# Key-value product of a linear attention: one masked product over 128 rows, or two products over 64 rows each

## The diff under test

The masked value tile is one tile, multiplied by the plain mask column. The product of a pair of heads is taken for each batch alone, over its own 64 rows as contraction, 34 columns wide: batch 0 into the first of the tile's two PSUM banks, batch 1 into the second. The copies out of PSUM are as many and as large as before, with another stride. The split mask, its clearing and its two copies at the start fall away.

```diff
-        own_mask = sb("own_mask", [P, T, 2])
-        v2 = sb("v2", [P, TPG, PAIRS, 2, 2 * VH])
+        vm = sb("vm", [P, TPG, NH * VH])
...
             def key_values(l, i):
 
-                due(pe, v2_made, 2 * (TPG * l.n + i + 1))
+                due(pe, vm_made, TPG * l.n + i + 1)
...
                 for j in range(PAIRS):
-                    n = 4 * VH
-                    last = pe.matmul(bank((PAIR0, PAIR1)[i] + j // 4)[:, n * (j % 4):n * (j % 4) + n],
-                                     kp[:, i, j * P:j * P + P], v2[:, i, j].rearrange("p b e -> p (b e)"),
-                                     start=True, stop=True)
+                    n = 2 * VH
+                    for b in range(2):
+                        r = batch_rows(b)
+                        last = pe.matmul(bank((PAIR0, PAIR1)[i] + b)[:, n * j:n * j + n],
+                                         kp[r, i, j * P:j * P + P], vm[r, i, n * j:n * j + n], start=True, stop=True)
                 last.then_inc(kv_mm, 1)
...
                 due(act, kv_mm, TPG * l.n + i + 1)
-                src = two_banks((PAIR0, PAIR1)[i]).rearrange("p k (n e) -> p k n e", e=2 * VH)
-                dst = kv[:, i].rearrange("p (k j) b e -> p k (j b) e", k=2)
+                src = two_banks((PAIR0, PAIR1)[i]).rearrange("p b (j e) -> p b j e", e=2 * VH)
+                dst = kv[:, i].rearrange("p j b e -> p b j e")
                 for n in range(2):
                     f, e = slice(FD * n, FD * n + FD), slice(VH * n, VH * n + VH)
                     act.copy(dst[f, :, :, e], src[f, :, :, e]).then_inc(kv_evac, 1)
...
                         due(act, v0_evac, TPG * l.n + i + 1)
-                        for n in range(2):
-                            act.mul(v2[:, i, :, n, :], v0[:, i, :, :].rearrange("p (j h) e -> p j (h e)", h=2),
-                                    own_mask[:, bass.ds(TPG * l.n + i, 1), n:n + 1].rearrange("p a b -> p (a b)")
-                                    ).then_inc(v2_made, 1)
+                        act.mul(vm[:, i, :], v0[:, i, :, :].rearrange("p h e -> p (h e)"),
+                                keep["mask"][:, bass.ds(TPG * l.n + i, 1)]).then_inc(vm_made, 1)
...
-            dve.memset(own_mask[:, :, :], 0.0).then_inc(mask_cleared, 1)
-            dve.wait_ge(mask_cleared, 1)
-            for n in range(2):
-                dve.tensor_copy(own_mask[batch_rows(n), :, n], keep["mask"][batch_rows(n), :]).then_inc(made, 1)
```

More of the change, by code:

```diff
@@ L349, in front @@
         vq = kp[:, :, :].rearrange("p i f -> p (i f)").bitcast(BF16).rearrange("p (c k) -> p c k", c=KC)
-        mask_cleared = sem("mask_cleared")
         made = sem("made")
-        MADE, PADDED = 5, 2
+        MADE, PADDED = 3, 2
         ctx_turned, ctx_evac = map(sem, ("ctx_turned", "ctx_evac"))
@@ L359, in front @@
         vk_mm, v0_evac, k1_evac = map(sem, ("vk_mm", "v0_evac", "k1_evac"))
-        kp_mm, kp_evac, v2_made = map(sem, ("kp_mm", "kp_evac", "v2_made"))
+        kp_mm, kp_evac, vm_made = map(sem, ("kp_mm", "kp_evac", "vm_made"))
         qp_mm, qp_evac_a, qp_evac_d = map(sem, ("qp_mm", "qp_evac_a", "qp_evac_d"))
@@ L951, in step @@
                     moments(l.n, NORM_A, stat, aggr)
-                    due(dve, v2_made, 2 * TPG * l.n)
+                    due(dve, vm_made, TPG * l.n)
                     due(dve, k3_made, l.n)
```

## The program it belongs to

```python
q_prime = jax.nn.relu(jnp.einsum('bhnd,fd->bhnf', q, Wqf))      # FD = 64 features
k_prime = jax.nn.relu(jnp.einsum('bhnd,fd->bhnf', k, Wkf))
k_prime = k_prime * attention_mask[:, None, :, None]
kv = jnp.einsum('bhnf,bhne->bhfe', k_prime, v)                  # HD = 16 values a head
qkv = jnp.einsum('bhmf,bhfe->bhme', q_prime, kv)
k_sum = jnp.sum(k_prime, axis=2)
qk_sum = jnp.einsum('bhmf,bhf->bhm', q_prime, k_sum)[..., None]
out = qkv / (qk_sum + 1e-08)
```

## Where the time went without the edit

| what | value |
|---|---|
| median of 3 runs | 1031.55 us (1029.22 to 1035.63) |
| the profiled execution | 1028.98 us, its span 1027.3 us |
| busy: VectorE, TensorE, ScalarE, GpSimd | 876.7, 723.2, 716.9, 651.4 us |
| key-value product, TensorE, mean of one fp32 pass | 291 ns, 256 passes |
| granted clock over the run | 0.875 |

### Its profile

How to read it: one execution, slowest core, us unless ns; L and a number is a source line. 1 busy time by engine, 2 the same in 40 slices (tenths; PEclk the granted TensorE clock), 3 DMA queues, 4 the chain that set the end, 5 groups by cost and what they waited for, 6 DMA issues and landing times.

```text
span 1027.3 us, 22147 instructions
## 1 busy us (share of the span) xinstructions
PE 723.2 (70%) x7479; PEld 450.2 (44%) x7573; DVE 876.7 (85%) x1638; ACT 716.9 (70%) x774; POOL 651.4 (63%) x637
## 2 busy tenths in 40 slices
PE   5788888897543666666666766667667667666798
PEld 4677767776330223323323333323333233234797
DVE  1868888888645999999999999999999999996433
ACT  3465555554123999899899899898898898896220
POOL 3323323332110899889899899898898898899100
PEclk9999999996655888888899888898898898898799
DMA  7322243332317676776565565565665665656511
GB/s 252 66 40 54 50 75 77 71 67 53 41 20 185 114 124 115 115 120 119 112 123 113 113 123 111 114 123 109 117 123 109 116 121 109 117 109 117 63 41 42
DMA packets 358217, 102.33 MB, mean 100 GB/s; under 512 B 345607, under 2 KB 356125, under 8 KB 358173
## 3 DMA queue, kind: packets, MB, share of 16 engines
q1 hardware_dynamic: 357968, 101.76, 51.3%
q10 hardware_dynamic: 204, 0.02, 0.0%
HBM read 12.34 MB, written 2.10 MB: 14 GB/s over the span
## 4 chain that ended last, share of the span: by engine, by line
DVE 31%; issue 29%; PE 6%; DVEq 1%; POOL 0%; DMA 0%; SPq 0%; POOLq 0%; ACT 0%
DVE s_score L1625 18%; DVE s_score L1633 11%; PE ps L1313 2%; PE ps L1272 1%; PE ps L1576 1%; PE ps L1323 1%; PE ps L1599 1%; PE ps L1297 1%; DVE qT L1413 0%; DVEq L1623 0%; DMA qT<-x_all 0%; DVE qT L1399 0%; DVE s_stats L1403 0%; POOL s_rstd L1456 0%; DVE s_rz L1640 0%
## 5 line engine op out<-in xcount | busy, mean ns | idle before, releaser
L1672 ACT ACTIVATE s_prob<-s_score,s_bias,sq_tile 128x2048 uint8<-128x2048 f32 x256 | 536.0, 2094 | 61.5 <-POOL s_bias L1690 57.3
L1699 POOL TENSOR_SCALAR s_pT<-v1T 128x2048 bf16<-128x2048 uint8 x256 | 486.7, 1902 | 21.2
L1576 PE MATMUL ps<-kT,v1T 128*128 128x512 bf16 x938 | 340.8, 444 | 216.9 <-DVE s_score L1633 190.4
L1633 DVE TENSOR_SCALAR_CACHE_REDUCE s_score<-ps,s_smax 128x1024 f32<-128x1024 f32 x256 | 327.8, 1281 | 0.7 <-PE ps L1576 0.7
L1625 DVE TENSOR_SCALAR_CACHE_REDUCE s_score<-ps 128x1024 f32<-128x1024 f32 x256 | 312.3, 1220 | 10.7 <-PE ps L1576 10.6
L1576 PEld LDWEIGHTS ps<-kT,v1T 128*128 128x128 bf16 x1024 | 63.1, 100 | 361.3 <-DVE s_score L1633 342.7
L1599 PEld LDWEIGHTS ps<-w,s_pT 128*128 128x128 bf16 x4096 | 148.5, 100 | 86.6 <-issue 37.7
L1599 PE MATMUL ps<-w,s_pT 128*128 128x16 bf16 x4096 | 145.3, 171 | 4.8 <-POOL s_pT L1699 4.8
L1690 POOL TENSOR_SCALAR s_bias<-s_smax,sq_tile 128x1 f32<-128x1 f32 x256 | 68.5, 267 | 55.4 <-DVE s_score L1633 34.2
L1158 POOL TENSOR_SCALAR f_k<-f_k 128x512 bf16<-128x512 f32 x8 | 5.0, 621 | 74.3 <-DVE f_k L1034 74.3
L1135 POOL TENSOR_SCALAR f_var_q<-f_mv 128x2 f32<-128x2 f32 x8 | 1.8, 223 | 72.5 <-DVE f_mv L853 72.5
(11 more groups left out here) (162 smaller groups left out, 930.4 us busy)
## 6 DMA issues: line engine op xcount, KB each, us to landing
v1T<-qT SPq DMA_DIRECT2D x32, 128.0 KB, 2.9
v1T<-s_prob SPq DMA_TRANSPOSE x256, 3.1
ctx<-in_ctx SPq DMA_DIRECT2D x8, 256.0 KB, 3.2
qT<-in_L_ffn_w SPq DMA_DIRECT2D x2, 1024.0 KB, 6.8
gu<-in_L_ffn_gate_up_proj SPq DMA_DIRECT2D x4, 512.0 KB, 5.9
qT<-x_all SPq DMA_DIRECT2D x16, 128.0 KB, 5.7
out<-qT SPq DMA_DIRECT2D x4, 512.0 KB, 2.7
x_all<-in_x SPq DMA_DIRECT2D x1, 1792.0 KB, 12.3
```

The lines of the kernel that those rows point to most:

```text
L1576: last = pe.matmul(bank((SA[at.k % 2], SB)[half] + n), q_tile[:, at.slot(), at.head() // 2, at.head() % 2, :], keep["kT"][:, at.head() // ...
L1633: dve.tensor_scalar(score[:, n, HALF:ROWS], both(SB), 1.0, smax[:, n, 0:1], ALU.mult, ALU.max, accum_out=smax[:, n, 1:2]).then_inc(max_b, 1)
L1672: act.activation(prob[:, at.k % NP, :], score[:, n, :], ACT.Exp, bias=bias[:, n:n + 1], scale=sq_tile[:, at.slot(), 0, at.head():at.head() ...
L1699: pool.tensor_scalar(pT[:, v.k % NV, :, :].rearrange("p (w j) q -> p w j q", j=2), words[:, v.k % NW, :].bitcast(U8).rearrange("p (w q j) ...
```

## Timing with the edit

The edit cost 1.5% of the run time.

The changed kernel took 1047.85 us (median of 4 runs, 1044.05 to 1053.53), the kernel before, beside it, 1033.59 us (1029.22 to 1035.92): a ratio of 1.0147, 95% interval 1.0111 to 1.0183. It is slower, by about 14 us, where about 1 us less was forecast. Of the changed kernel the execution of 1044.05 us was profiled, with a span of 1042.3 us. The attention loop is not where it went: from VectorE's first score to the end it is 706.0 us before (321.33 to 1027.3) and 707.1 us after (335.21 to 1042.3). The other 13.9 us lie ahead of it, in the front stage.

What follows compares the result with a forecast made beforehand. VectorE was taken to bound the untouched attention loop, TensorE and VectorE in turns the front stage. 8 x (0 to -0.2) us plus a few tenths at the start, about 1 us off 1031.55, gave 1030.5 us, range 1025 to 1038.

Steps and rivals of the forecast that it cites:

- the pairs over two row groups overlap: Front stage, key-value product: a round of two passes in about 109 ns, 55 ns a pass, about 3.7 us a group.
- the weight load of 128 columns sets the pace and not the stream: Key-value product on TensorE: the 128-column weight load, not the 68 streamed columns, costs the about 109 ns a pass.
- TensorE gets nothing, or a few tenths either way: Key-value product in each front-stage group: about 3.7 us in the new form against 3.68 us before.
- the sum: Whole kernel: 8 x (0 to -0.2) us, with a few tenths at the start, about 1 us in 1031.55.
- a loss passes through: Front-stage groups: a longer key-value product delays what follows; no size given apart from the strongest way to slower.
- a gain is swallowed: Front-stage groups: a shorter product is mostly lost in later waits, TensorE's 0.43 us and VectorE's 1.35 us.
- ScalarE's saved time is off the path: Front-stage masks: two multiplications instead of four save about 0.9 us a group, but end 2.60 us before yT's copy.
- The few tenths forecast at the start: Start of the kernel: a few tenths of a us saved where the mask's split goes.
- The strongest way to slower: Key-value product: row groups' loads do not overlap, 7.0 us, 3.3 more per group, 1058 us; slower by over 1%: 0.12.

## Review

### Why the prediction was wrong

The main cause of the measured outcome: the new key-value product takes as long as the old one but each row of the array streams half as many columns in that time (64 passes of 34 columns, each over half of the rows, instead of 32 passes of 68 over all), and behind it TensorE's clock falls from 2.4 to 1.2 GHz for some 3.5 us, though the engine is busy throughout. The eight passes of the value projection that stand there took 3.24 to 3.59 us instead of 1.94 in four of the first seven groups. The changed kernel took 1047.85 us against 1033.59, a ratio of 1.0147 (1.0111 to 1.0183). With the product alone changed and the masks left as they were it was 1.0161; with one mask multiplication a tile but the product still 68 columns wide over all rows 1.0031 (0.9998 to 1.0064). With the whole change, but 68 columns streamed by each product instead of 34, at the same 3.76 us a group, no fall followed and it took 1037.49 us, 10.4 us less. With 34 columns over all 128 rows, no row groups, the clock fell again and it took 1042.74 us, a ratio of 1.0085 (1.0051 to 1.0120). How narrow a stream the clock bears, and why only some of the products are followed by a fall, these runs leave open.

Point by point.

- That the pairs over two row groups overlap, 55 ns a pass and about 3.7 us a group, was right: 3.76 us, before 3.68. The Trainium skill, "TensorEngine Tiling (Array Packing)", section "Key Properties", says that different tiles can load weights and multiply in parallel; the 64 passes in 3.76 us agree with it.
- That the weight load of 128 columns sets the pace and not the stream was right, and is now measured from both sides: 34 columns over all rows 3.65 us for 32 passes, 68 columns 3.68 us; over the two row groups 3.76 us at either width.
- The step that failed is the one that followed from these: "TensorE gets nothing, or a few tenths either way", so the sum is about zero. It took an equal duration for an equal effect. The passes behind the product, which the change does not touch, went from 1.94 us to between 3.24 and 3.59 us in four of seven groups. The sum had no term for the clock, although the same stage of the kernel before ran at full clock up to its last group (1.00 from 37.52 to 237.50 us) and so had something to lose. The Trainium skill, "TensorE: Matmul & The Clock Gate", section "What's actually happening", says that the throttled state is the default and that activity releases it. The trace agrees in this, that the clock fell behind the part that streams less and came back behind eight passes of 256 columns. It shows besides that a TensorE recorded as busy without a gap can lose its clock: 0.54 over the 3.47 us behind the product.
- That a loss passes through was right, and on the whole too mild; that a gain is swallowed was not put to the test, as there was none. In the third group the value projection behind the product lost 1.6 us and the group 2.77 us (32.22 against 29.45), since ScalarE takes the projection out ahead of the hidden tile that VectorE waits for: that wait rose from 0.63 to 2.51 us. In each of the four groups with a slow projection the product and the two pieces behind it took about 1.8 us longer together, and the next product came later by 4.2, 2.8, 1.9 and 1.1 us. Over the seven intervals between products it is 10.5 us in the two traces, of which some 1.4 us are a fall ahead of the second product.
- That ScalarE's saved time is off the path was right: 0.8 us less in a group (0.94 against 1.76), and the kernel with only the mask multiplications changed was no faster (1035.51 us).
- The few tenths forecast at the start, where the mask's split goes, can't be seen. The time up to the first product differs by up to 4.5 us between executions of the same instructions, by the clock of the first query projection (1.97 or 3.76 us). So 2.6 us of the 15 between the two traces can't be put down to the change.
- The strongest way to slower that was named, weight loads that do not overlap and 7.0 us a product, did not happen: it took 3.76 us. The kernel came out slower for a reason that was not on the list.

### What to carry to other kernels

Where a matmul is bound by its weight load, halving the columns of each pass saves nothing, and it can cost the clock of whatever runs behind it: before such a change, look at whether the stretch is at full clock now, and cost the passes behind it at the lower level too (here 1.94 and 3.5 us). When passes that a change doesn't touch get slower, compare the granted clock of the two traces by stretches of a few microseconds; a mean over the run (0.875 and 0.864 here) hides it. And look at who stands in line behind these passes: in the third group here one copy in ScalarE's order carried a delay of 1.6 us on into a group longer by 2.8 us.

### What the runs showed of the hardware

- A busy TensorE can lose half its clock with no gap in its record, behind 3.76 us of matmuls that stream 34 columns for each 128-column fp32 weight load. With 68 columns in the same time, in row groups or not, it kept it in all of the seven groups.
- Streaming 68 columns instead of 34 under the same weight loads cost nothing: 3.76 us in both cases for 64 passes over two row groups, and 3.68 against 3.65 us for 32 passes over all rows.
- Not every product is followed by a fall: four, six and five of seven in the three executions profiled with the narrower stream. Nor does every fall stand behind a product: one in the changed kernel and two in that with 34 columns over all rows came ahead of one (3.32, 3.14 and 3.44 us for eight passes, 1.89 in the kernel before). The same instructions at the start of the kernel, too, ran at the full clock in one execution and at half in another.
